# Graph-network kernel: the one-hots of the two edge counts built by another form of compare, one of them shared

## The diff under test

The place one-hot of a group, one `tensor_tensor` compare of 512 columns (float32 in, bf16 out), becomes four `tensor_scalar` compares of 128 columns, of a bf16 row of column numbers with one number per partition. In pass 0 the tile one-hot is made once, into the buffers of the count, and the score's product reads it from there; in pass 1 the scores' and the count's tile one-hots differ and both are made. The order on VectorE within a step changes, and TensorE's count waits on two semaphores instead of one.

```diff
 def count(g):
-    gate(e, "pe", sem("counts_hot"), grp(n, g))
+    gate(e, "pe", sem("tile_hot" if n == 0 else "dst_tile_hot"), grp(0, g))
+    gate(e, "pe", sem("place_hot"), grp(n, g))
...
-def hot_counts(g):
-    place, tile = [(F_SLO, F_SHI), (F_DREL, F_M)][n]
+def place(g):
+    field = [F_SLO, F_DREL][n]
+    gate(e, "dve", sem("counted"), grp(n, g, a=-2))
+    for q in range(Q):
+        oh = e.tensor_scalar(OHN[:, g.par(2), q, :], iotab[:, :], FLD[:, field, g.c * Q + q:g.c * Q + q + 1], None,
+                             ALU.is_equal)
+    oh.then_inc(sem("place_hot"), 1)
+
+def dst_tile(g):
     vs = bass.ds(g.times(Q), Q)
-    gate(e, "dve", sem("counted"), grp(n, g, a=-2))
-    e.tensor_tensor(OHN[:, g.par(2), :, :], FLD[:, place, vs].unsqueeze(2).to_broadcast([P, Q, P]),
-                    iotaf[:, :].unsqueeze(1).to_broadcast([P, Q, P]), ALU.is_equal)
-    e.tensor_tensor(THOT[:, g.par(2), :, :], FLD[:, tile, vs].unsqueeze(2).to_broadcast([P, Q, TILES]),
+    e.tensor_tensor(THOT[:, g.par(2), :, :], FLD[:, F_M, vs].unsqueeze(2).to_broadcast([P, Q, TILES]),
                     iotaf[:, 0:TILES].unsqueeze(1).to_broadcast([P, Q, TILES]), ALU.is_equal)\
-        .then_inc(sem("counts_hot"), 1)
+        .then_inc(sem("dst_tile_hot"), 1)
 def own_tile(g):
     vs = bass.ds(g.times(Q), Q)
-    e.tensor_tensor(HIS[:, :, :], FLD[:, F_SHI, vs].unsqueeze(2).to_broadcast([P, Q, TILES]),
+    his = THOT[:, g.par(2), :, :] if n == 0 else HIS[:, :, :]
+    if n == 0:
+        gate(e, "dve", sem("counted"), grp(n, g, a=-2))
+    e.tensor_tensor(his, FLD[:, F_SHI, vs].unsqueeze(2).to_broadcast([P, Q, TILES]),
...
-                    HIS[:, :, :], ALU.mult).then_inc(sem("score_read"), 1)
+                    his, ALU.mult).then_inc(sem("score_read"), 1)
...
-steps(e, [(1, own_tile), (0, hot_counts)] if n < 2 else [(0, own_tile)], flat=True)
+steps(e, [[(0, own_tile), (0, place)], [(1, own_tile), (0, place), (0, dst_tile)], [(0, own_tile)]][n], flat=True)
```

## The computation

```
z_src = z[src]; z_dst = z[dst]
src_m = _moments(z_src, wm)          # mean, 2nd and 3rd central moment over the edges
dst_m = _moments(z_dst, wm)
a = z_src @ blk[0] + z_dst @ blk[K] + ex @ w_e + ...
w = softmax of leaky(a) over the edges of each dst
return jax.ops.segment_sum(w[:, None] * (z_src + ez), dst, num_segments=N)
```

## Where the time went without the edit

| what | value |
|---|---|
| median of three runs | 6499.74 us |
| the profiled execution: own time / span | 6510.32 us / 6508.5 us |
| busy: PE, DVE, ACT, POOL | 4606.3 (71%), 3876.3 (60%), 1946.4 (30%), 4586.9 us (70%) |
| the chain that ended last, by engine | POOL 70%, issue 22%, DVE 3%, PE 2%, DMA 1% |
| the chain, by line | POOL line 324 into SH 59%, POOL line 324 into G 11% |
| line 463, DVE, place one-hot, 440 times | 305.0 us busy, 693 ns of one; idle before 156.8 us |
| line 378, ACT, distance, 441 times | 489.8 us busy, 1111 ns of one; idle before 45.8 us |
| line 383, ACT, one-hot, 441 times | 462.2 us busy, 1048 ns of one; idle before 0.0 us |

### Its profile

How to read it: one execution, slowest core, us unless ns; L and a number is a source line. 1 busy time by engine, 2 the same in 40 slices (tenths; PEclk the granted TensorE clock), 3 DMA queues, 4 the chain that set the end, 5 groups by cost and what they waited for, 6 DMA issues and landing times.

```text
span 6508.5 us, 170113 instructions
## 1 busy us (share of the span) xinstructions
PE 4606.3 (71%) x45208; PEld 3921.5 (60%) x45209; DVE 3876.3 (60%) x12912; ACT 1946.4 (30%) x3386; POOL 4586.9 (70%) x4710
## 2 busy tenths in 40 slices
PE   3997984799895479989745556665556664778786
PEld 2776974677795357779735555554555553445454
DVE  6777653677664433366554445554444555888998
ACT  2996100699210069911000000000000001222222
POOL 1777777577777577777747777747777774777773
PEclk8665555566555555555555555555555555565665
DMA  2222543222454322245446666646666663555554
GB/s 62 53 53 66 129 115 89 54 52 54 100 128 98 67 53 57 57 109 128 110 118 183 188 190 194 196 137 181 185 188 193 196 198 78 119 120 126 126 127 85
DMA packets 823718, 775.16 MB, mean 119 GB/s; under 512 B 373126, under 2 KB 641019, under 8 KB 823289
## 3 DMA queue, kind: packets, MB, share of 16 engines
q10 hardware_dynamic: 395135, 339.57, 19.2%
q0 software_dynamic: 150704, 209.25, 17.1%
q1 hardware_dynamic: 277450, 221.07, 10.4%
HBM read 550.93 MB, written 220.83 MB: 119 GB/s over the span
## 4 chain that ended last, share of the span: by engine, by line
POOL 70%; issue 22%; DVE 3%; PE 2%; DMA 1%; DVEq 0%; ACT 0%; ACTq 0%; SPq 0%; POOLq 0%
POOL SH L324 59%; POOL G L324 11%; PE bank L1107 1%; PE bank L1096 0%; DMA tab_d<-TB 0%; DVE T L945 0%; DMA SH<-tab_d,SRCI 0%; PE rows L620 0%; PE rows L1176 0%; DMA held_d<-SH 0%; DMA FLD<-rec_d,CVI 0%; PE bank L604 0%; DVE OEF L733 0%; DVE T L1247 0%; DVE T L1243 0%
## 5 line engine op out<-in xcount | busy, mean ns | idle before, releaser
L324 POOL DMA_INDIRECT SH<-tab_d,SRCI x3910 | 3828.2, 979 | 1488.3 <-issue 1190.1
L620 PE MATMUL rows<-G,OEF 128*128 128x68 f32 x5280 | 1224.3, 424 | 333.4 <-ACT G L688 274.4
L620 PE MATMUL rows<-MSG,OEF 128*128 128x64 f32 x3520 | 854.0, 424 | 818.2 <-DVE MSG L764 816.2
L620 PEld LDWEIGHTS rows<-G,OEF 128*128 128x128 f32 x5280 | 1159.0, 329 | 399.3 <-issue 379.8
L620 PEld LDWEIGHTS rows<-MSG,OEF 128*128 128x128 f32 x3520 | 783.7, 328 | 874.2 <-issue 821.7
L733 DVE TENSOR_SCALAR OEF<-iotab,FLD 128x128 f32<-128x128 bf16 x4400 | 1154.9, 341 | 13.0 <-ACT FLD L543 11.6
L324 POOL DMA_INDIRECT G<-tab_d,SRCI x782 | 750.5, 960 | 306.1 <-issue 238.1
L726 DVE TENSOR_TENSOR ACC<-ACC,rows 128x68 f32 (+1 forms) x1320 | 295.1, 224 | 1013.9 <-PE rows L620 706.4
L604 PE MATMUL bank<-KS,OT 128*128 x7920 | 589.4, 237 | 223.7 <-DVE OT L402 180.2
L697 ACT ACTIVATE SG<-PR 128x256 f32<-128x256 f32 x440 | 183.2, 416 | 1779.8 <-SPq L347 1516.9
L604 PEld LDWEIGHTS bank<-KS,OT 128*128 128x128 bf16 x7920 | 527.3, 130 | 293.3 <-issue 269.9
(11 more groups left out here) (314 smaller groups left out, 4607.5 us busy)
## 6 DMA issues: line engine op xcount, KB each, us to landing
G<-held_d ACTq DMA_DIRECT2D x440, 256.0 KB
held_d<-SH SPq DMA_DIRECT2D x392, 256.0 KB
G<-held_d ACTq DMA_DIRECT2D x660, 136.0 KB
ROWB<-rows_d ACTq DMA_DIRECT2D x660, 128.0 KB
held_d<-SH SPq DMA_DIRECT2D x588, 136.0 KB
SH<-tab_d,SRCI POOLq DMA_INDIRECT x3910
G<-held_d ACTq DMA_DIRECT2D x220, 128.0 KB
held_d<-G SPq DMA_DIRECT2D x196, 128.0 KB
```

The costliest lines, as they stand in the source:

```text
L324: e.indirect_dma_start(out=fresh(n, p)[:, q, 0:w], out_offset=None, in_=tabs[n][:, :], in_offset=bass.IndirectOffsetOnAxis(ap=SRCI[:, c:c ...
L620: mm = e.matmul(B[5 + g.par(2)][:, 0:w], OEF[:, g.par(2), q * P:(q + 1) * P], src(g, q), start=(q == 0), stop=(q == Q - 1))
```

## Timing with the edit

Faster: a run takes 0.57% less time than it did.

The changed kernel takes 6464.48 us (median; 6460.19 to 6468.62) against 6501.11 us for the kernel before in the same comparison: ratio 0.9943, 95% interval 0.9931 to 0.9955, 36.6 us less. The forecast was 6443 us (6420 to 6485): the right side and inside the range, but at two thirds of the gain that the sum gave.

A forecast was written before the change was run, and what follows sets the result against it. The prediction took GpSimd's gathers to bound all six passes (POOL 70% of the chain of waits); gathers at 1.266 instead of 1.351 us save 28 us per pass, 56 in two, perhaps 60, giving 6443 us, range 6420 to 6485.

The forecast's parts named there:

- the gain that the sum gave: Score loops of passes 0 and 1: 28 us saved per pass, 56 in two, perhaps 60; kernel at 6443 us.
- that saved VectorE time counts for nothing: Score loops of passes 0 and 1: ScalarE sets their pace, so saved VectorE time is worth nothing unless gathers move.
- the 2.16 us that ScalarE's two lines add up to: Score loops of passes 0 and 1: ScalarE's lines 378 and 383 set the pace, 2.16 us a step.
- 28 us saved per pass, 56 in two: Counting loops of passes 0 and 1: 337 gathers in about 455 us would take 427 us at 1.266 us each.
- the four new compares as harmless: Replacing line 463: pass 5 makes four such compares per group, 276 ns each, and its gathers still go at 1.261 us.
- the pace of pass 2's score loop: Pass 2's score loop, without counts: a gather every 1.266 us, taken for the freed loops instead of 1.351 us.
- Perhaps 60 as pass 0 has fewer tile compares: Pass 0 drops one tile compare, which perhaps raises the saving of two passes from 56 to 60 us.
- The rival that was named: Four compares hold GpSimd 0.08 us a step longer, 35 us over 440 steps: 6535 us; slower by over 0.2%: chance 0.05.

## Review

### Why the prediction was right on the side and wrong on pass 1

**Main cause.** The kernel ends on GpSimd's gathers, six passes one after the other, and before the change every third gather of the score loops of passes 0 and 1 took 1.29 us on average instead of 0.95, because VectorE's 512-column compare of two SBUF inputs kept it waiting. The change frees the gathers of pass 0 alone: 160 instead of 148 in 200 us, and the pass takes 1026.8 instead of 1063.5 us. That is, within some 4 us, the whole measured gain of 36.6 us (6501.11 to 6464.48 us). Pass 1 stays at 148 gathers in 200 us and at 1074.1 us (1075.7 before).

**Right: that saved VectorE time counts for nothing, and gather time for everything.** The new compares take 334.4 us against 305.0 us of the wide one, yet the kernel is faster. And the kernel that keeps the order and the sharing but has the wide compare put back takes 6505.18 us (6497.32 us for the kernel before beside it), with 147 and 148 gathers in 200 us in the two loops: the wide compare does hold them up. One figure on the way was off and entered no sum: a step of the score loop takes 2.06 us, not the 2.16 us that ScalarE's two lines add up to, as they overlap.

The Trainium skill, "SBUF — State Buffer", section "Who interferes with whom", says that a VectorE instruction with two SBUF inputs contends with a GpSimd instruction that reads SBUF. The trace agrees: of 148 gathers in 200 us of pass 0 before, the 50 that started within the wide compare took 1.288 us on average, the other 98 about 0.95. The same section of the Trainium skill reports that in a probe `tensor_tensor` did not stall DMA as `tensor_copy` did. For these gathers, which GpSimd issues and whose row numbers lie in SBUF, the measurement decides: they were stalled.

**Wrong: "28 us saved per pass, 56 in two".** The sum took the four new compares as harmless wherever they stand, because pass 5 makes the same form without loss. In pass 1 they stand directly ahead of two two-input tile compares, and a gather that starts in the last 0.2 us of the four waits to the end of the tile compares, 0.26 to 0.42 us, 0.35 on average. The wide compare took 0.34 us from a gather, so pass 1 gained only 1.6 us. Two runs show that this place in the order is the cause. With the wait for the count moved between the place compares and the tile compares, the same instructions take 6432.06 us, with 159 gathers in 200 us in pass 1. With only one tile compare behind the four they take 6436.36 us; a gather is then held for 0.24 us at most, which is too little to catch the next one. Nor do the two tile compares hold gathers so long by themselves: behind four narrow two-input compares (6439.84 us) a gather that started 0.04 us behind the start of the first waited for 0.08 us, to the end of that one alone.

Pass 5 could not have shown it: the instruction behind its four compares (line 795 of the kernel before) takes one of its two inputs from PSUM, and the 76 gathers that started within the four in 600 us took 0.99 us at most. Pass 3 of the kernel before does show it. There four compares of that form, with float32 out, at times stand directly ahead of a two-input multiply (line 764):

```profile
4255.73 0.87 DVE L733 TENSOR_SCALAR OEF<-iotab,FLD 128x128 f32<-128x128 bf16 x4
...
4256.35 1.40 POOL L324 DMA_INDIRECT SH<-tab_d,SRCI  x1 [0.30 <-issue]
4256.51 0.42 DVE L764 TENSOR_TENSOR MSG<-SG,G 128x256 f32<-128x256 f32 x1
```

Of the five gathers that started 0.11 to 0.17 us ahead of such a multiply in passes 3 and 4, two were held to its end (1.37 and 1.40 us); the other three took 1.01 to 1.03 us. So the hold is not certain there, and it is too rare to show in a pass's mean.

**Too small: the gain of pass 0.** The forecast took the pace of pass 2's score loop, 1.266 us per gather, for the freed loop; it is 1.25 us, and the pass gained 36.7 us instead of 28. The 200 us from which the 1.266 us was read lie close behind the pass's start, and five gathers in their first 30 us took 1.52 to 2.03 us. "Perhaps 60 as pass 0 has fewer tile compares" gave the sharing far too small a part. With the four compares but the sharing undone in pass 0 the kernel takes 6488.61 us and pass 0 is back at 148 gathers: the sharing pays by taking the tile compares away from behind the place compares. That the measured time lies inside the range is therefore in part luck: one pass gained more than it was given and the other almost nothing.

**Why it is all or nothing.** Three free gathers take 3.75 us and two steps of the loop 4.09 us. Where a gather can be held for more than the difference, 0.34 us, the gathers fall into step with the loop: three to every two steps, 200 x 3/4.09 = 147 in 200 us, which is the count of every held loop (147 or 148). The mean hold is then that difference, whichever instruction causes it: 0.34 to 0.36 us before the change and 0.35 us in pass 1 after it. 110 times 0.34 us are 37 us, and the freed passes gained 36.7 us (pass 0) and, with the wait between, 34.6 us (pass 1, 1075.7 to 1041.1). A shorter hold costs little: with one tile compare behind the four, 157 gathers in 200 us with holds of up to 0.24 us, and 1048.7 us for pass 1. That holds just below 0.34 us free the loop was not tried by itself.

**The rival that was named, the four compares holding GpSimd longer than the one (6535 us), did not come about** where a wait follows them: in pass 0 gathers that start within them take 0.96 us on average, 1.01 at most. Its price was a little too high besides: 0.76 and 0.69 us differ by 0.07 us, not 0.08, which makes 31 us over 440 steps and not 35. Alone the four compares cost a gather 0.07 us at most here, and it is with the two-input compares right behind them that they cost more. The same section of the Trainium skill names `tensor_scalar`, the operation of these compares, among those that can contend with GpSimd, in a mode that uses both ports. No run here shows the mode.

**Left open.** What in the chip makes four one-input compares and the two-input compares behind them one hold was not settled. One such compare in that place, behind three narrow two-input ones, was not enough (6437.28 us, 158 gathers in 200 us in pass 1). Nor is it known where the four compares without the sharing gain their 8.7 us, as both loops stay at 147 or 148 gathers in 200 us in the execution that was profiled.

### What to carry to other kernels

When a kernel ends on GpSimd's gathers, look in the timeline for gathers that are longer than their neighbours and at what VectorE was in when they started; the cost of a VectorE instruction is then what it does to the gathers, and not its own busy time. Two cures were measured here: several narrow two-input instructions in place of one wide one (6439.84 us with four 128-column compares of two SBUF inputs, both passes freed, against 6505.18 us with one of 512 columns in the same place), and an order in which a wait, and not more two-input work, follows a run of one-input compares (6432.06 us). And if a few steps of a loop take a little longer than a whole number of gathers (here two steps 4.09 us, three gathers 3.75), expect a hold to lock the gathers to the loop: count gathers per stretch, pass by pass, before you multiply a saving by the number of passes.

### What was not expected of the hardware

- A gather is held only if it starts during the compare. Gathers that had started 0.1 to 0.5 us ahead of the 512-column compare kept their 0.95 us, and so did five that started within 0.04 us of its start; those that started 0.1, 0.25 and 0.5 us after its start took 0.47, 0.32 and 0.06 us more. Each held gather ended 0.82 us behind the end of the compare that held it.
- Narrow two-input compares in a row let a gather in between them: with four of 128 columns and two of 100 in a row, no gather in 200 us of pass 1's loop took longer than 1.06 us.
- Behind four one-input compares the same two 100-column compares held gathers for up to 0.42 us, to the end of the second one, and also gathers that started in the first 0.04 us of the first of the two.
